# Routed attention: weighted sums with the probabilities moving, and denominators from products with ones

## The chip, the cores and the metric

The kernel runs on one core of one Trainium2 chip. The metric is the device time of one execution in microseconds (us), the median of the runs shown.

## What is computed

The program is a two-layer decoder. The change lies in the attention of layer 1, over 64 columns (sequence positions) of 128 tokens each, with 16 heads of 8 features. The part of the reference that matters:

```python
attn_logits = jnp.einsum('hbsd,hbtd->hbst', q, k) * scale
attn_logits = attn_logits + _cope(q, attn_logits, pos_emb)   # routed positions
attn = jax.nn.softmax(attn_logits, axis=-1)
out = jnp.einsum('hbst,hbtd->hbsd', attn, v)
out = out.transpose(2, 1, 0, 3).reshape(S, B, D_MODEL)
return out @ Wo + bo
```

The change concerns the last three lines: the division by the softmax's denominator, the weighted sum over the values, and the product with `Wo`.

## The kernel before

`phase_cope` holds this attention (tag `at`). Its engines run one loop, written out once per engine, over the 64 columns in groups of four; 128 tokens lie on the 128 partitions. One step of the loop (`main`) works on several columns at once, each at another stage: `after` gets its gates, `nxt` its positions and tables, `here` its routing on VectorE and its logits, `last` its maximum, exponentials and transposes, `before` its weighted sums, `oldest` its division, output product and residual. `front` spreads the loading, normalizing and projecting of the next group over the four steps.

TensorE's order in a step is fixed: `mix(last)` (L1846), `positions(nxt)` (L1817), for `oldest` a transpose of the divided result (L1863), `tables(nxt)` (L1827), for `oldest` the product with `wo` (L1868), `gates(after)` (L1808), for `before` the weighted sums (L1878), for `last` the transposes of the probabilities (L1888), and `products(here)` (L1835 and L1839). The gates, the positions, the tables and the transposes share the two halves of the PSUM tile `pa`, which ScalarE empties (L1926, L1934, L1942, L1988); the semaphores `a_ready` and `a_used` hand them over. Each float32 product appears in the profile as two MATMUL instructions, a transpose as one.

ScalarE's order in a step: `place`, positions, the copy of the transposed result `ot` (L1970), the copies of the tables (L1942), the tanh of the gates (L1926), the integer halves (L1949, L1950), 16 exponentials (L1981), and the four copies of the transposed probabilities `prt` (L1988). The transposes L1888 wait until all 16 exponentials are done (`exp_done`).

VectorE's step is the routing: six predicated copies (L2095) with the bit masks for them (L2056), between which stand `divide(oldest)` (L2062, L2064), `largest(last)` (L2081) and `finish(oldest)` (L2075, which waits for `wo_ready`). At the start of the routing a small copy (L2090) fills column 0 of the table. The values `va` are written once per group of four (L2033).

The weighted sum of a head multiplies with the transposed probabilities `prt` as the stationary operand and 9 moving columns: 8 features and a column of ones, whose sum is the denominator:

```python
for h in range(AH):
    sums = pe.matmul(pz[:, h * (AD + 1):(h + 1) * (AD + 1)], prt[:, h, :],
                     va[:, before[2], before[1], h, :], start=True, stop=True)
```

So the result stands with tokens on partitions; `divide` takes 16 reciprocals per token and multiplies, TensorE transposes the result (L1863), ScalarE copies it (L1970), and L1868 multiplies with `wo`.

Of the kernel before, what the change touches and what calls it, by code (L numbers as in the profile page):

```python
# [6 lines left out]
ALU = mybir.AluOpType  # L7
ACT = mybir.ActivationFunctionType
# [8 lines left out]
P = 128  # L17
A, S, D = 128, 64, 128
TOK = A * S
T = 4  # L20
# [1569 lines left out]
def phase_cope(nc, w, x, ys, out, const, route):  # L1590
# [13 lines left out]
    HG = 4  # L1604
# [6 lines left out]
    with Phase(nc, "at") as ph:  # L1611
# [17 lines left out]
        kz = ph.sb("kz", [D, 2, HG, GT])  # L1629
        va = ph.sb("va", [P, 2, T, AH, AD + 1])  # L1630
        th = ph.sb("th", [P, AH, P])
# [8 lines left out]
        prt = ph.sb("prt", [P, AH, P])  # L1640
        rec = ph.sb("rec", [P, AH])
        o = ph.sb("o", [P, D])
        ot = ph.sb("ot", [D, P])
# [5 lines left out]
        stored = [ph.sem("stored0"), ph.sem("stored1")]  # L1649
        s = ph.sems("w_loaded", "w_ready", "x_used", "y_used", "xb_done", "stats_done", "rstd_done", "normed", "m_ready", "m_kept",  # L1650
                    "v_added", "a_ready", "a_used", "tanh_done", "kept", "rounded", "th_used", "sh_done",
                    "low_ready", "place_done", "routed", "mixed", "at_ready",
                    "max_done", "exp_done", "o_ready", "o_done", "ot_ready", "ot_kept", "wo_ready", "added")
        src, dst = column_groups(x), column_groups(out)
# [36 lines left out]
        def count(c, more):  # L1691

            return c[0] * T + (c[1] + more)
# [41 lines left out]
        def _(pool):  # L1735
            pool.sem_inc(s["xb_done"], 2)
            pool.memset(va[:, :, :, :, :].rearrange("p j t h d -> p (j t h) d")[:, :, AD:AD + 1], 1.0)
            pool.drain()
            pool.wait_ge(s["w_loaded"], 16 * len(loads))

# [32 lines left out]
        def _(pe):  # L1773
# [82 lines left out]
            def main(here, nxt, after, last, before, oldest):  # L1856
# [4 lines left out]
                if oldest:  # L1861
                    pe.wait_ge(s["o_done"], count(oldest, 1))
                    pe.transpose(pz[:, 0:P], o[:, :], const["ident"]).then_inc(s["ot_ready"], 1)  # L1863
                if nxt:
                    tables(nxt, use_of("t", here, nxt, after))
                if oldest:
                    pe.wait_ge(s["ot_kept"], count(oldest, 1))
                    pe.matmul(pz[:, P:2 * P], ot[:, :], wo[:, :], start=True, stop=True).then_inc(s["wo_ready"], 1)  # L1868
                if after:
                    gates(after, use_of("k", here, nxt, after))  # L1870
                if before:

                    pe.wait_ge(s["a_used"], use_of("t", here, nxt, after, last) + 2)

                    pe.wait_ge(s["added"], count(before, 1))
                    pe.wait_ge(s["v_added"], before[0] + 2)
                    for h in range(AH):
                        sums = pe.matmul(pz[:, h * (AD + 1):(h + 1) * (AD + 1)], prt[:, h, :],  # L1878
                                         va[:, before[2], before[1], h, :], start=True, stop=True)
                    sums.then_inc(s["o_ready"], 1)  # L1880
                if last:
# [15 lines left out]
        def _(act):  # L1897
# [40 lines left out]
            def tables(c, base):  # L1938

                for n in range(NG):  # L1940
                    act.wait_ge(s["a_ready"], base + (NG + n + 1))
                    act.activation(tab[:, c[1] % 2, n * HG:(n + 1) * HG, 1:W],  # L1942
                                   pa[:, n % 2].rearrange("p (h q) -> p h q", h=HG), ACT.Copy).then_inc(s["a_used"], 1)
                act.drain().then_inc(s["kept"], 1)

# [14 lines left out]
            def main(here, nxt, after, last, before, oldest):  # L1960
# [5 lines left out]
                if nxt:  # L1966
                    positions(nxt, use_of("t", here, nxt, after))
                if oldest:
                    act.wait_ge(s["ot_ready"], count(oldest, 1))
                    act.activation(ot[:, :], pz[:, 0:P], ACT.Copy).then_inc(s["ot_kept"], 1)  # L1970
                if nxt:
# [23 lines left out]
        def _(dve):  # L1995
# [17 lines left out]
            def front(g, gs, half, k):  # L2013
# [17 lines left out]
                if k == 3:  # L2031
                    dve.wait_ge(s["m_ready"], g * 4 + 4)
                    dve.tensor_tensor(va[:, gs].rearrange("p t h d -> p (t h) d")[:, :, 0:AD],  # L2033
                                      pm[:, :].rearrange("p (k d) -> p k d", d=AD),
                                      bv[:, :, :].rearrange("p t (h d) -> p (t h) d", h=AH), ALU.add)
                    dve.drain().then_inc(s["v_added"], 1)
# [21 lines left out]
            def divide(c):  # L2058

                dve.wait_ge(s["o_ready"], count(c, 2))  # L2060
                got = pz[:, 0:AH * (AD + 1)].rearrange("p (h d) -> p h d", h=AH)
                dve.reciprocal(rec[:, :], got[:, :, AD])  # L2062
                dve.drain()
                dve.tensor_tensor(o[:, :].rearrange("p (h d) -> p h d", h=AH), got[:, :, 0:AD],  # L2064
                                  rec[:, :].rearrange("p (h o) -> p h o", o=1).broadcast_to((P, AH, AD)), ALU.mult)
                dve.drain().then_inc(s["o_done"], 1)
# [17 lines left out]
            def main(here, nxt, after, last, before, oldest):  # L2084
                if nxt:
                    round_gates(nxt)
                if here:
                    c = here[1] % 2
                    dve.wait_ge(s["kept"], count(here, 1))
                    dve.tensor_copy(tab[:, c, :, 0:1], tab[:, c, :, 1:2])  # L2090
                    bits(c, NB)
# [196 lines left out]
```

## Time and profile before

| what | value |
|---|---|
| median of 3 runs | 5181.11 us (5170.9 to 5184.77) |
| the profiled execution | 5158.15 us, of which the span is 5156.4 us |
| busy in the span | PE 82%, PEld 56%, DVE 69%, ACT 50%, POOL 25% |
| first weighted sums (L1878) of the attention | 2032.96 us after the span's start |
| last ones | 4245.12 us |

PE is TensorE's matmuls, PEld its weight loads, DVE VectorE, ACT ScalarE, POOL GpSimd. Busy shares over the span mix several phases; what this change touches lies between about 1871 us and 4260 us. A matmul's busy time counts it while it passes through the array, so a busy PE is not PE at its peak. "Granted clock" is the share of TensorE's full clock that it was given in a stretch: 1.00 is 2.4 GHz, 0.50 is 1.2 GHz.

### The profile page before, as it was taken

To read this page: it belongs to the slowest core of one execution; us is meant where nothing else is said; L and a number is where in the kernel's file an instruction comes from. 1 tells how busy PE (TensorE), PEld (TensorE's weight loads), DVE (VectorE), ACT (ScalarE), POOL (GpSimd) and SP (SyncE) were. 2 spreads that over 40 slices of the span, in tenths; PEclk is the share of its full clock that TensorE was granted. 3 is DMA by queue.
4 is the path that set the end of the run, shared out by engine and by line. 5 is a ranking of instruction groups with operands and counts; after the bars stand their busy time and mean duration, and the time that the engine had idled before them with its cause. 6 is when DMAs were issued, how large, how long until landed. Compare 5 with 4: busy or idle time off the path is not lost. (4 is left out here: it accounts for less than half of the span.)

```text
span 5156.4 us, 66430 instructions
## 1 busy us (share of the span) xinstructions
PE 4218.5 (82%) x18848; PEld 2908.0 (56%) x18913; DVE 3564.1 (69%) x5612; ACT 2571.9 (50%) x5063; POOL 1295.6 (25%) x1071
## 2 busy tenths in 40 slices
PE   2699997778785968999999999999999986776259
PEld 1233333777555954555656555555556566776258
DVE  5899996444433428888888888888988873444733
ACT  2667665444224745555555555555555543442025
POOL 1277774111272011111111100111111001111543
PEclk9899998777777977776777776777777776776579
DMA  1000001000112220000000000000000002100222
GB/s 40 0 0 0 0 0 60 23 26 24 43 61 60 68 63 5 9 9 5 9 9 9 9 6 8 9 9 5 9 9 9 3 3 75 31 24 26 72 84 68
DMA packets 146444, 126.81 MB, mean 25 GB/s; under 512 B 20138, under 2 KB 129595, under 8 KB 145476
## 3 DMA queue, kind: packets, MB, share of 16 engines
q1 hardware_dynamic: 132388, 94.04, 6.1%
q0 software_dynamic: 13824, 29.98, 1.9%
q8 instruction: 108, 1.77, 0.1%
q14 instruction: 124, 1.02, 0.1%
HBM read 77.47 MB, written 47.01 MB: 24 GB/s over the span
## 5 line engine op out<-in xcount | busy, mean ns | idle before, releaser
L2095 DVE COPY_PREDICATED at_tab<-at_bit,at_tab 128x1040 f32<-128x1040 int16 (+5 forms) x384 | 838.7, 2184 | 36.7
L1878 PEld LDWEIGHTS at_pz<-at_va,at_prt 128*128 128x128 f32 x2048 | 439.9, 330 | 112.3 <-issue 95.5
L480 POOL TENSOR_TENSOR sc_drive<-sc_num,sc_wx 128x1024 f32<-128x1024 f32 x128 | 457.0, 3571 | 179.5 <-DVE sc_wx L499 111.3
L1878 PE MATMUL at_pz<-at_va,at_prt 128*128 128x9 f32 x2048 | 445.7, 362 | 21.0 <-issue 12.6
L1934 ACT ACTIVATE at_vint<-at_pa,at_cols 128x512 int32<-128x512 f32 x256 | 174.4, 687 | 366.0 <-PE at_pa L1817 364.0
L915 DVE SCALAR_TENSOR_TENSOR m_cm<-m_pq,m_dm 128x512 f32<-128x512 f32 x128 | 88.5, 691 | 327.8 <-ACT m_dm L785 191.3
L1808 PE MATMUL at_pa<-at_qz,at_kf 32*128 32x512 f32 x512 | 292.3, 1028 | 25.1 <-ACT at_th L1926 24.9
L504 DVE TENSOR_TENSOR_SCAN sc_h<-sc_decay,sc_drive 128x1024 f32<-128x1024 f32 x128 | 291.8, 2280 | 5.5 <-POOL sc_drive L480 5.5
L1763 POOL TENSOR_TENSOR at_xb<-at_x_in,at_bo 128x512 f32<-128x512 f32 x16 | 40.6, 2539 | 956.2 <-DVEq L2076 956.1
L1817 PEld LDWEIGHTS at_pa<-at_tri,at_th 128*128 128x128 f32 x2048 | 246.8, 194 | 58.9 <-issue 30.2
L1981 ACT ACTIVATE at_pr<-at_at,at_mx 128x128 f32<-128x128 f32 x1024 | 270.9, 415 | 15.7 <-DVEq L2082 9.0
L1817 PE MATMUL at_pa<-at_tri,at_th 128*128 128x128 f32 x2048 | 254.0, 281 | 19.4 <-ACT at_vint L1934 13.8
L1514 ACT ACTIVATE f_hid<-f_pf,f_ws 128x128 f32<-128x128 f32 x840 | 240.0, 368 | 46.0 <-PE f_pf L1467 45.8
L1888 PE MATMUL at_pa<-all_ident,at_pr 128*128 128x128 f32 x1024 | 239.0, 424 | 25.8 <-ACT at_pr L1981 25.7
L1846 PE MATMUL at_at<-at_step,all_ident 128*128 128x512 f32 x512 | 257.5, 650 | 0.7 <-issue 0.7
L396 PE MATMUL sc_kin<-sk_delta,sc_near 128*128 (+1 forms) x512 | 249.5, 610 | 7.1 <-ACTq L441 5.8
L382 PE MATMUL sc_py<-sc_hc,all_ident 128*128 128x512 f32 x512 | 247.3, 605 | 8.9 <-ACT L_xn_t L454 6.8
L1827 PE MATMUL at_pa<-at_pos,at_qf 32*128 32x512 f32 x512 | 253.2, 679 | 0.0
L1749 POOL DMA_INDIRECT at_yt<-ys,at_from_row x136 | 238.1, 1751 | 49.9 <-issue 49.9
L1926 ACT ACTIVATE at_th<-at_pa 128x512 f32<-128x512 f32 x256 | 143.8, 596 | 202.3 <-PE at_pa L1808 199.3
L2056 DVE TENSOR_SCALAR at_bit<-at_sh 128x1040 int16<-128x1040 int16 (+5 forms) x384 | 241.7, 629 | 0.0
L1839 PE MATMUL at_at<-at_tab,all_ident 128*128 128x512 f32 x512 | 240.4, 613 | 1.4 <-DVEq L2100 1.4
(315 smaller groups left out, 8971.4 us busy)
## 6 DMA issues: line engine op xcount, KB each, us to landing
f_xr<-xs SPq DMA_DIRECT2D x76, 129.0 KB, 2.0
f_xr<-xs SPq DMA_DIRECT2D x140, 64.0 KB, 1.7
ys<-f_yo SPq DMA_DIRECT2D x136, 64.0 KB, 1.6
m_c_in<-in_ctx SPq DMA_DIRECT2D x32, 256.0 KB, 3.4
x<-m_xo SPq DMA_DIRECT2D x32, 256.0 KB, 2.2
r_x_in<-x SPq DMA_DIRECT2D x32, 256.0 KB, 2.6
W_wt<-in_l0f_cat SPq DMA_DIRECT2D x1, 4624.0 KB
W_wt<-in_l1f_cat SPq DMA_DIRECT2D x1, 4624.0 KB
```

Of the source, the lines that this page charges most:

```text
L382: last = pe.matmul(py[:, cols], const["ident"], hc[:, n % 2, cols], start=(n == 0), stop=(n == N - 1))
L396: last = pe.matmul(kin[:, cols], near[:, n, :], delta[:, bass.ds(c * CH + q * HALF, HALF)], start=False, stop=True, skip_group_check=True)
L480: pool.tensor_tensor(drive[:, s], num[:, s], wx[:, s], ALU.mult).then_inc(drive_done, 1)
L504: dve.tensor_tensor_scan(h[:, :], decay[:, n % 2], drive[:, n % 2], 0.0, ALU.mult, ALU.add)
L1808: pe.matmul(pa[:, n % 2].rearrange("p (h q) -> p h q", h=HG), kf[own, c[2], tok_of(c)], qz[own, c[2], :, tok_of(c)], start=True, stop=True ...
L1817: last = pe.matmul(pa[:, n % 2, h * P:(h + 1) * P], th[:, n * HG + h, :], tri[:, :], start=True, stop=True)
L1827: pe.matmul(pa[:, n % 2], qf[own, c[2], tok_of(c)], pos[own, n * HG * P:(n + 1) * HG * P], start=True, stop=True).then_inc(s["a_ready"], 1)
L1846: last = pe.matmul(at[:, n * HG:(n + 1) * HG, :], const["ident"], step[:, n * HG:(n + 1) * HG, :], start=False, stop=True, skip_group_chec ...
L1878: sums = pe.matmul(pz[:, h * (AD + 1):(h + 1) * (AD + 1)], prt[:, h, :], va[:, before[2], before[1], h, :], start=True, stop=True)
L1981: exps = act.activation(pr[:, c, h, :], at[:, h, :], ACT.Exp, bias=mx[:, c, h:h + 1])
L2056: dve.tensor_scalar(bit[:, k % 2, :, 0:n], sh[:, c, :, 0:n], 2 << k, None, ALU.bitwise_and)
L2095: dve.copy_predicated(tab[:, c, :, 0:n], bit[:, k % 2, :, 0:n], tab[:, c, :, 1 << k:W])
```

## The change

The operands of the weighted sums trade places. For head `n * 4 + h` the stationary operand becomes a block of 32 columns of `va`, which is zero except for the 8 columns of that head; the moving operand becomes `prt` of the head, 128 columns. Four heads are accumulated into one band of 32 partitions of `pz`, so the result stands with features on partitions, already transposed. A second set of 16 such products, with a constant `one` in place of `va`, gives every feature's row its denominator. `divide` takes the reciprocal of a whole 128 x 128 tile out of PSUM and multiplies into `ot`. The transpose L1863 and the copy L1970 go, and the product with `wo` moves ahead of the tables. The copy into column 0 of the table moves from VectorE (L2090) to ScalarE. `va` is widened and cleared by GpSimd, and written by four instructions in place of one.

```diff
-        va = ph.sb("va", [P, 2, T, AH, AD + 1])
+        va = ph.sb("va", [P, 2, T, AH, HG * AD])
-        rec = ph.sb("rec", [P, AH])
-        o = ph.sb("o", [P, D])
+        o = ph.sb("o", [D, P])
+        one = ph.sb("one", [P, HG, HG * AD])
...
-            pool.memset(va[:, :, :, :, :].rearrange("p j t h d -> p (j t h) d")[:, :, AD:AD + 1], 1.0)
+            pool.memset(va[:, :, :, :, :].rearrange("p j t h d -> p (j t h d)"), 0.0)
+            pool.memset(one[:, :, :].rearrange("p h d -> p (h d)"), 0.0)
             pool.drain()
+            for h in range(HG):
+                pool.memset(one[:, h, h * AD:(h + 1) * AD], 1.0)
+            pool.drain().then_inc(s["va_clear"], 1)
...
                 if oldest:
                     pe.wait_ge(s["o_done"], count(oldest, 1))
-                    pe.transpose(pz[:, 0:P], o[:, :], const["ident"]).then_inc(s["ot_ready"], 1)
+                    pe.matmul(pz[:, P:2 * P], ot[:, :], wo[:, :], start=True, stop=True).then_inc(s["wo_ready"], 1)
                 if nxt:
                     tables(nxt, use_of("t", here, nxt, after))
-                if oldest:
-                    pe.wait_ge(s["ot_kept"], count(oldest, 1))
-                    pe.matmul(pz[:, P:2 * P], ot[:, :], wo[:, :], start=True, stop=True).then_inc(s["wo_ready"], 1)
...
-                    for h in range(AH):
-                        sums = pe.matmul(pz[:, h * (AD + 1):(h + 1) * (AD + 1)], prt[:, h, :],
-                                         va[:, before[2], before[1], h, :], start=True, stop=True)
-                    sums.then_inc(s["o_ready"], 1)
+                    for h in range(HG):
+                        for n in range(NG):
+                            out_t = pe.matmul(pz[n * 32:n * 32 + 32, 0:P], va[:, before[2], before[1], n * HG + h, :],
+                                              prt[:, n * HG + h, :], start=(h == 0), stop=(h == HG - 1),
+                                              skip_group_check=True)
+                    for h in range(HG):
+                        for n in range(NG):
+                            out_t = pe.matmul(pz[n * 32:n * 32 + 32, P:2 * P], one[:, h, :], prt[:, n * HG + h, :],
+                                              start=(h == 0), stop=(h == HG - 1), skip_group_check=True)
+                    out_t.then_inc(s["o_ready"], 1)
...
# ScalarE, end of tables(c)
+                act.drain()
+                act.activation(tab[:, c[1] % 2, :, 0:1], tab[:, c[1] % 2, :, 1:2], ACT.Copy)
                 act.drain().then_inc(s["kept"], 1)
...
-                if oldest:
-                    act.wait_ge(s["ot_ready"], count(oldest, 1))
-                    act.activation(ot[:, :], pz[:, 0:P], ACT.Copy).then_inc(s["ot_kept"], 1)
...
# VectorE, values of a group
-                    dve.tensor_tensor(va[:, gs].rearrange("p t h d -> p (t h) d")[:, :, 0:AD],
-                                      pm[:, :].rearrange("p (k d) -> p k d", d=AD),
-                                      bv[:, :, :].rearrange("p t (h d) -> p (t h) d", h=AH), ALU.add)
+                    dve.wait_ge(s["va_clear"], 1)
+                    for h in range(HG):
+                        dve.tensor_tensor(
+                            va[:, gs].rearrange("p t (n h) d -> p h (t n) d", h=HG)[:, h, :, h * AD:(h + 1) * AD],
+                            pm[:, :].rearrange("p (n h d) -> p h n d", h=HG, d=AD)[:, h],
+                            bv[:, :, :].rearrange("p t (n h d) -> p h (t n) d", h=HG, d=AD)[:, h], ALU.add)
...
# VectorE, divide(c)
-                got = pz[:, 0:AH * (AD + 1)].rearrange("p (h d) -> p h d", h=AH)
-                dve.reciprocal(rec[:, :], got[:, :, AD])
+                dve.reciprocal(o[:, :], pz[:, P:2 * P])
                 dve.drain()
-                dve.tensor_tensor(o[:, :].rearrange("p (h d) -> p h d", h=AH), got[:, :, 0:AD],
-                                  rec[:, :].rearrange("p (h o) -> p h o", o=1).broadcast_to((P, AH, AD)), ALU.mult)
+                dve.tensor_tensor(ot[:, :], pz[:, 0:P], o[:, :], ALU.mult)
...
# VectorE, start of the routing
-                    dve.tensor_copy(tab[:, c, :, 0:1], tab[:, c, :, 1:2])
```

## Rows read from the trace of the kernel before

**Rows 1.** Busy times by stretch: attention phase, two single columns; PEclk is the granted clock.

```profile
core 0: us, PE busy (x) PEld busy (x) DVE busy (x) ACT busy (x) POOL busy (x), PEclk, DMA share, GB/s
...
2100.00:4150.00 2050.00, 1920.05 (x7217) 1199.92 (x7217) 1766.86 (x1588) 1138.07 (x2199) 273.84 (x197) 0.73 0.03 8
...
3069.26:3103.54 34.28, 33.27 (x124) 20.46 (x123) 31.88 (x39) 18.18 (x37) 15.85 (x13) 0.70 0.04 12
...
3328.91:3361.13 32.22, 31.52 (x124) 20.09 (x123) 30.13 (x25) 18.40 (x37) 0.00 (x0) 0.76 0.00 1
```

**Rows 2.** Timeline of one column, in order of time: start, us, engine, line, [idle before <-releaser].

```profile
3069.26 7.00 PE L1878 MATMUL at_pz<-at_va,at_prt 128*128 128x9 f32 x32
...
3072.26 4.23 ACT L1981 ACTIVATE at_pr<-at_at,at_mx 128x128 f32<-128x128 f32 x16
...
3076.62 3.77 PE L1888 MATMUL at_pa<-all_ident,at_pr 128*128 128x128 f32 x16 [0.36 <-ACT at_pr L1981]
...
3080.32 2.09 PE L1835 MATMUL at_at<-at_kz,at_qf 32*128 32x512 f32 x8
...
3082.33 3.72 PE L1839 MATMUL at_at<-at_tab,all_ident 128*128 128x512 f32 x8
...
3089.33 3.89 PE L1817 MATMUL at_pa<-at_tri,at_th 128*128 128x128 f32 x32
...
3093.05 0.27 PE L1863 MATMUL at_pz<-all_ident,at_o 128*128 128x128 f32 x1
...
3094.02 0.28 ACT L1970 ACTIVATE at_ot<-at_pz 128x128 f32<-128x128 f32 x1
...
3097.57 0.80 PE L1868 MATMUL at_pz<-at_wo,at_ot 128*128 128x128 f32 x2
...
3097.68 0.60 ACT L1942 ACTIVATE at_tab<-at_pa 128x512 f32<-128x512 f32 x1 [0.87 <-PE at_pa L1827]
...
3098.30 2.10 PE L1808 MATMUL at_pa<-at_qz,at_kf 32*128 32x512 f32 x4
...
3100.41 1.09 ACT L1926 ACTIVATE at_th<-at_pa 128x512 f32<-128x512 f32 x2 [2.13 <-PE at_pa L1808]
```

**Rows 3.** Waits in the attention phase, 2100 to 4150 us: us in total, times, longest.

```profile
DVE at_mx L2081 <- PE at_at L1846: 102.6, 14, 8.3
...
DVE at_xo L2075 <- PE at_pz L1868: 54.9, 32, 3.6
```

**Rows 4.** Busy times by stretch: three parts of the first column.

```profile
3069.26:3082.40 13.14, 12.78 (x58) 10.49 (x57) 12.14 (x13) 10.78 (x25) 0.00 (x0) 0.50 0.01 2
...
3082.40:3093.25 10.85, 10.85 (x50) 6.78 (x49) 9.91 (x20) 2.58 (x4) 7.09 (x8) 1.00 0.02 6
...
3093.25:3097.57 4.32, 4.32 (x9) 1.17 (x8) 4.13 (x4) 2.75 (x5) 3.41 (x4) 0.83 0.10 30
```

**Rows 5.** Groups of instructions by form, whole span: busy us, mean ns.

```profile
L2062 DVE RECIPROCAL at_rec<-at_pz 128x16 f32<-128x16 f32 x64 | 16.5, 257 | 19.7 <-PE at_pz L1878 13.1 <-issue 2.6
...
L1390 DVE RECIPROCAL R_gate<-r_share 128x64 f32<-128x64 f32 x1 | 0.6, 553 | 0.1
...
L2064 DVE TENSOR_TENSOR at_o<-at_pz,at_rec 128x128 f32<-128x128 f32 x64 | 18.7, 292 | 4.8
...
L2033 DVE TENSOR_TENSOR at_va<-at_pm,at_bv 128x512 f32<-128x512 f32 x16 | 11.1, 692 | 18.2 <-PE at_pm L1795 15.2 <-issue 2.9
...
L1737 POOL MEMSET at_va<- 128x128 f32 x1 | 0.3, 327 | 282.4 <-POOLq L51 282.4
...
L802 POOL MEMSET m_cv<- 128x32 f32 x2 | 0.3, 153 | 216.3 <-POOLq L51 216.3
...
L1745 POOL COPY at_from_row<-R_row 128x4 int32<-128x4 int32 x6 | 2.1, 358 | 11.8 <-DMA at_tri<-in_at_tri 11.8
```

**Rows 6.** Groups of instructions on ScalarE and VectorE, attention phase: busy us, mean ns.

```profile
L1950 ACT ACTIVATE at_sh<-at_vint 128x16 int16<-128x16 int16 x56 | 14.5, 259 | 0.0
...
L2090 DVE COPY at_tab<-at_tab 128x16 f32<-128x16 f32 x57 | 10.3, 182 | 7.3 <-issue 1.2
```

More of the change, by code:

```diff
@@ L1649, in phase_cope @@
         stored = [ph.sem("stored0"), ph.sem("stored1")]
-        s = ph.sems("w_loaded", "w_ready", "x_used", "y_used", "xb_done", "stats_done", "rstd_done", "normed", "m_ready", "m_kept",
+        s = ph.sems("w_loaded", "w_ready", "va_clear", "x_used", "y_used", "xb_done", "stats_done", "rstd_done", "normed", "m_ready", "m_kept",
                     "v_added", "a_ready", "a_used", "tanh_done", "kept", "rounded", "th_used", "sh_done",
                     "low_ready", "place_done", "routed", "mixed", "at_ready",
-                    "max_done", "exp_done", "o_ready", "o_done", "ot_ready", "ot_kept", "wo_ready", "added")
+                    "max_done", "exp_done", "o_ready", "o_done", "wo_ready", "added")
         src, dst = column_groups(x), column_groups(out)
```

## Prediction

> **What bounds the kernel now.** I read the attention phase first as a whole. Over its steady 2050 us TensorE is busy for 1920 us and VectorE for 1767 us, with a granted clock of 0.73 on the mean [rows 1]. Two engines that full can each be the bound, so the order of waits decides. VectorE waits for TensorE, 102.6 us before the maximum and 54.9 us before the residual [rows 3]; no wait of that size runs the other way. VectorE is the follower, and the length of a column is TensorE's.
>
> Then one column in order of time [rows 2]. Its sums start at 3069.26 and take 7.00 us. ScalarE meanwhile finishes the tanh, the integer halves and the 16 exponentials, which run from 3072.26 to 3076.49. The transposes follow at 3076.62, after a wait of 0.36 us that ScalarE ended. This is the row that matters most here: between the start of the sums and the transposes lie 7.36 us, and they are ScalarE's as well as TensorE's. The sums are hidden under ScalarE's chain with 0.36 us to spare. A shorter block of sums gains nothing; one longer than 7.36 us costs all its excess.
>
> Last the clock. From the sums through the transposes to L1835 it is 0.50; when L1835 ends, with its row bands at work together, it rises, stays at 1.00 through L1839, L1846 and L1817, and falls again among the tables L1827, of which one band runs at a time (0.83 on the mean of that stretch) [rows 4]. Columns with the same instructions come in two lengths, 34.28 us at a mean clock of 0.70 and 32.22 us at 0.76 [rows 1]: the difference of 2.06 us goes with the clock.
>
> **The sums.** 32 matmul instructions with 9 moving columns go; they took 7.00 / 32 = 0.219 us each at clock 0.50, the pace of loading 128 stationary columns [rows 2, 4]. In their place come 32 products, so 64 instructions, each with 128 moving columns. L1817 has that moving size: 3.89 / 32 = 0.12 us each at clock 1.00 [rows 2, 4]. At half clock I take 0.219 us, the measured pace for passing 128 columns, so in single file 64 x 0.219 = 14.0 us, or 64 x 0.12 = 7.8 us if the clock were up.
>
> Whether they go in single file is the question. Each writes one of four bands of 32 partitions, and four neighbours in the order write different bands. No row shows products split by output band. The nearest is L1835, split into four bands of input rows: its 8 instructions took 2.09 us at clock 0.50, where the 8 full-height ones of L1839, of the same moving size, took 3.72 us at full clock, which is about 7.4 us at half: 3.5 at once [rows 2, 4]. Taken over, the sums last 14.0 / 3.5 = 4.0 us, inside the 7.36 us. From 14.0 / 7.36 = 1.9 at once on they cost nothing. I take 4.0 us, price zero; the other end is single file, +6.6 us a column.
>
> The only source on output bands is the Trainium skill, "TensorE: Matmul & The Clock Gate", Part 3 (Packing small matmuls): three column tiles of 32 outputs ran 2.38 times as fast as one after another. My estimate from that page is 14.0 / 2.38 = 5.9 us, hidden as well; that measurement was not float32 with 128 columns, and no run here shows it.
>
> **TensorE's other steps.** The transpose L1863 takes about 0.2 us at the end of the positions; the product with `wo` takes its place, two instructions of 0.12 us [rows 2]: nothing. It waits for `divide`, which VectorE does early in its routing. At the old place the product goes: it started at 3097.57 and the gates at 3098.30, so 0.73 us [rows 2]. How much of it is kept? The second pair of gates' instructions can't move, as it needs the bank that the last copy of a table frees at 3097.68 + 0.60 = 3098.28. The first can, and then its tanh no longer stands in front of the second's. The two together take 1.09 us, one 0.60 (the copy L1942 has its size) [rows 2], so the second starts 0.49 us sooner, and through the two banks the third and fourth too. I take 0.45 us a column, between 0 (all is given back) and 0.73 (all is kept). About 60 of the 64 columns have all stages: 60 x 0.45 = 27 us.
>
> **ScalarE.** The copy L1970 of 0.28 us goes, at 3094.02, where it stood between two users of `pa`; the new copy of 128 x 16 takes 0.26 us as L1950 does, plus a drain of some 0.1 us [rows 2, 6]. It stands behind the last table copy, ahead of the first tanh, which is queued behind it. ScalarE idles 2.13 us there for the gates [rows 2], still about 1.4 us when they start sooner: nothing. Without that cover it would be 0.36 x 60 = 22 us. VectorE gets `kept` later by as much, but a whole column ahead of its use.
>
> **VectorE.** The reciprocal grows from 16 to 128 elements. Its price rises from 257 ns at 16 to 553 ns at 64, 6.2 ns an element, so 0.95 us at 128: +0.69 us [rows 5]. The multiplication keeps its size. The copy L2090 saves 0.18 us [rows 6]. Writing `va` becomes four instructions of 128 x 128, at 0.29 us as L2064, for one of 0.69: +0.48 us a group, +0.12 a column [rows 5]. Together +0.63 us a column, 40 us over all 64. The cover is VectorE's waits: 157.5 us in 57 columns, 2.8 us each [rows 3]. The 54.9 us before the residual go by themselves, since the product with `wo` now comes some 4.5 us earlier; what is late next is the maximum, where VectorE waits the rest. If it were the bound, the 40 us would show in full.
>
> **Start.** GpSimd clears 4096 elements a partition. From 153 ns at 32 and 327 ns at 128, 1.8 ns an element, that is 7.5 us, with the small ones some 8.5 us; it stood idle for 11.8 us there for the weights [rows 5], so the first gather is not later. No DMA is added; the store of a group starts a little sooner.
>
> **The clock.** The product with `wo` adds two full-array instructions at the end of the stretch at full clock, where a transpose stood, and the short kind of column is the one that keeps its clock through the tables. I let a tenth of the 60 columns go from 34.28 to 32.22 us: 6 x 2.06 = 12 us; the ends are none and all (124 us).
>
> **Sum.** 27 + 12 = 39 us off the profiled execution's 5158.15 us, 5119 us. The median of the runs shown lies 23 us above that execution, so I forecast 5181 - 39 = 5142 us for the median. With 0.2 to 0.73 us a column and none to a third of the columns changing kind, this case spans 12 to 85 us, so 5096 to 5169 us.
>
> **Rivals.**
> *Single file, slower.* If products to different output bands don't run together, the sums take 14.0 us at half clock, since one band at a time didn't hold the clock in L1827 [rows 4]. Then 14.0 - 7.36 = 6.6 us come onto TensorE's path, less 0.45: 60 x 6.2 = 370 us, 5551 us. It decides below 1.9 at once. For it: no row has such products, and where the array was split by rows each band wrote a PSUM bank of its own, while here all four write one. Against it: the row bands of L1835.
> *The clock carries over.* Denser sums could raise the clock for the transposes and L1835. L1835 at full clock would save 1.0 us of its 2.09, and the transposes perhaps 0.9 of 3.77 before ScalarE's copies limit them: 1.9 x 60 = 114 us more, 5028 us. Against it: TensorE then idles some 3 us until the exponentials are done.
> *The gain is given back.* The 0.45 us only moves L1839 nearer to the rise of the clock, and runs part of it at half clock, or the tip goes the other way in some columns: 5181 us. For it: the two lengths of columns with the same instructions [rows 1] show that where the clock changes can cost more than the gain.
>
> **Chances.** Hidden sums and earlier gates 0.64; the clock carries over 0.07; given back 0.13; single file 0.16. The range leaves out single file and most of the carried clock, and takes in the rest: 5080 to 5195 us. About 0.3% (15 us) is what a measurement of this kernel can tell from no change. Faster by more: nearly all of the first case and the second, 0.69. Within: the third and a sliver of the first, 0.14. Slower: single file and a little besides, 0.17.
>
> **What would show it.** Sums of about 4 us with the transposes still about 7.4 us after their start, and a wait for the exponentials of some 3 us: the first step. Reciprocals of about 0.95 us and no wait before the residual: VectorE. Gates directly behind the tables and columns some 0.45 us shorter: the gain. Sums of 7.8 or 14 us with the exponentials long done would make the prediction wrong, and so would a VectorE that no longer waits for the maximum.

## The result and the profile after

The changed kernel took 5106.14 us (median of 4 runs, 5093.64 to 5108.65) beside 5176.0 us for the kernel before (4 runs): a ratio of 0.986, 95% interval 0.9839 to 0.9881, so some 70 us faster. Timed again beside later experiments it gave 0.9901 (0.9875 to 0.9927), some 47 us. Differences of 0.3 to 0.4 points between experiments timed apart therefore prove little, and the two values are the base for what follows. The forecast was 5142 us, 39 us faster than the 5181 us on record then: direction and range held, the size was too small.

One column after the change, in order of time (start, us, engine, line, what ended the idle time before it):

```profile
3048.92 1.93 PE L1880 MATMUL at_pz<-at_prt,at_va 128*32 128x128 f32 x32
...
3050.63 1.93 PE L1885 MATMUL at_pz<-at_prt,at_one 128*32 128x128 f32 x32
...
3051.91 4.23 ACT L1987 ACTIVATE at_pr<-at_at,at_mx 128x128 f32<-128x128 f32 x16
...
3056.28 3.51 PE L1895 MATMUL at_pa<-all_ident,at_pr 128*128 128x128 f32 x16 [3.72 <-ACT at_pr L1987]
...
3071.60 0.39 PE L1867 MATMUL at_pz<-at_wo,at_ot 128*128 128x128 f32 x2
...
3071.91 3.55 PE L1831 MATMUL at_pa<-at_pos,at_qf 32*128 32x512 f32 x8
...
3075.53 4.58 PE L1812 MATMUL at_pa<-at_qz,at_kf 32*128 32x512 f32 x8
```

The two sums, 32 products in 64 instructions, take 1.71 + 1.93 = 3.64 us, the transposes still start 7.36 us after the first of them, and 3.72 us of that is now a wait for the exponentials. The `wo` product stands behind the positions, and the gates follow the tables directly. All this is as forecast.

Groups of instructions by form, whole span, to set against [rows 5, 6]:

```profile
L2070 DVE RECIPROCAL at_o<-at_pz 128x128 f32<-128x128 f32 x64 | 61.3, 957 | 12.2 <-PE at_pz L1885 5.7 <-issue 3.2
...
L1952 ACT ACTIVATE at_tab<-at_tab 128x16 f32<-128x16 f32 x64 | 14.9, 234 | 5.4
...
L2041 DVE TENSOR_TENSOR at_va<-at_pm,at_bv 128x128 f32<-128x128 f32 x64 | 14.1, 283 | 19.3 <-PE at_pm L1799 15.2 <-issue 4.1
...
L1737 POOL MEMSET at_va<- 128x4096 f32 x1 | 3.5, 3511 | 283.4 <-POOLq L51 283.4
```

Busy times and granted clock from 2100 to 4150 us (PE, PEld, DVE, ACT, POOL, clock), to set against [rows 1]:

```profile
2100.00:4150.00 2050.00, 1701.12 (x9202) 973.71 (x9190) 1863.17 (x1613) 1172.70 (x2269) 254.67 (x196) 0.80 0.03 8
```

Waits in the same stretch, to set against [rows 3] (us in total, times, longest; `PE at_pm L1788 <- DVEq L2035` means that TensorE waited at line 1788 for line 2035 of VectorE):

```profile
PE at_pa L1895 <- ACT at_pr L1987: 211.7, 59, 4.3
...
DVE at_mx L2088 <- PE at_at L1850: 48.3, 14, 5.4
...
PE at_pm L1788 <- DVEq L2035: 23.8, 11, 4.9
...
PE at_pz L1880 <- DVEq L2083: 13.9, 6, 3.2
...
PE at_pa L1821 <- DVEq L2051: 6.3, 6, 1.6
```

The kernel before had two waits of TensorE for VectorE of more than 1 us in that stretch:

```profile
PE at_pm L1784 <- DVEq L2029: 9.3, 6, 1.6
...
PE at_pz L1878 <- DVEq L2076: 3.4, 2, 1.8
```

The profile of the second timing of the changed kernel shows how far such sums differ between two executions:

```profile
DVE at_mx L2088 <- PE at_at L1850: 68.0, 14, 8.5
...
PE at_pm L1788 <- DVEq L2035: 30.2, 10, 4.9
...
PE at_pz L1880 <- DVEq L2083: 17.4, 6, 3.2
```

Three things stand out. VectorE is now the fuller engine: 1863 us, where TensorE has 1701. VectorE's 54.9 us of waiting for the `wo` product are gone, and its wait for the maximum is down from 102.6 to 48.3 or 68.0 us. And TensorE's waits for VectorE have grown: 23.8 or 30.2 us for the normalised rows (L2035; 9.3 before) and 13.9 or 17.4 us for the residual (L2083; 3.4 before).

### The profile page after: what moved, and what is told of

It is laid out like the page before. It is cut to its first block and busy times, and to the rows that moved or that the text cites. A ratio compares the mean times of both kernels' runs of the same rounds, so it can differ in the third digit from the quotient of the medians.

```text
span 5091.8 us, 70454 instructions
## 1 busy us (share of the span) xinstructions
PE 3923.4 (77%) x20832; PEld 2620.7 (51%) x20897; DVE 3608.5 (71%) x5596; ACT 2573.7 (51%) x5063; POOL 1284.6 (25%) x1076
## 5 line engine op out<-in xcount | busy, mean ns | idle before, releaser
L1895 PEld LDWEIGHTS at_pa<-all_ident,at_pr 128*128 128x128 f32 x1024 | 183.1, 211 | 279.1 <-issue 224.5
L1812 PE MATMUL at_pa<-at_qz,at_kf 32*128 32x512 f32 x512 | 317.9, 978 | 8.6 <-ACT at_th L1933 3.2
L1767 POOL TENSOR_TENSOR at_xb<-at_x_in,at_bo 128x512 f32<-128x512 f32 x16 | 42.9, 2684 | 914.7 <-DVEq L2083 914.6
L1831 PE MATMUL at_pa<-at_pos,at_qf 32*128 32x512 f32 x512 | 226.5, 649 | 5.4 <-ACT at_tab L1949 2.0
L1753 POOL DMA_INDIRECT at_yt<-ys,at_from_row x136 | 217.5, 1600 | 49.9 <-issue 49.9
L1467 PE MATMUL f_pf<-f_xt,f_ws 128*128 128x128 f32 x1680 | 227.8, 279 | 0.0
```

Of the source, the lines that this page charges most:

```text
L1467: last = pe.matmul(pf[:, u % 2, f // 2, f % 2 * P:f % 2 * P + P], ws[:, u % U, f * P:(f + 1) * P], xt[:, u % 2, :], start=True, stop=True)
L1812: pe.matmul(pa[:, n % 2].rearrange("p (h q) -> p h q", h=HG), kf[own, c[2], tok_of(c)], qz[own, c[2], :, tok_of(c)], start=True, stop=True ...
L1895: turned = pe.transpose(pa[:, hg % 2, h * P:(h + 1) * P], pr[:, c, hg * HG + h, :], const["ident"])
```

## The experiments

Each ratio is to the kernel before, timed on the same chip, with its 95% interval. The stretch is 2100 to 4150 us throughout. Code is shortened: `...` stands for what is left out. In the predictions of the runs, "after" is the changed kernel.

### The sums and the place of the product

The first four set two reasons for the gain against each other: the new place of the `wo` product, or the denser sums and the clock.

`e1_wo_back`: everything of the change except the place of the product.

```diff
-                if oldest:
-                    pe.wait_ge(s["o_done"], count(oldest, 1))
-                    pe.matmul(pz[:, P:2 * P], ot, wo, ...).then_inc(s["wo_ready"], 1)
                 if nxt:
                     tables(nxt, ...)
+                if oldest:
+                    pe.wait_ge(s["o_done"], count(oldest, 1))
+                    pe.matmul(pz[:, P:2 * P], ot, wo, ...).then_inc(s["wo_ready"], 1)
                 if after:
                     gates(after, ...)
```

> The changed kernel with one part undone: the product with wo stands behind the tables again, ahead of the gates; everything else stays. Two theories of the 70 us that the change saved. Place: most of it is the 0.84 us a column that the stretch from the tables to the gates became shorter, because nothing stands between them any more; then about 50 of the 70 us come back, ratio to the kernel before about 0.996. Density: most of it is TensorE's clock, raised by the denser sums, and the place itself is worth only the 0.3 to 0.45 us a column that I forecast; then 20 to 27 us come back, ratio about 0.991.

`e2_no_ones`: the second set of products left out, and with it the denominators; the reciprocal is taken of the value sums.

```diff
-                    for h in range(HG): for n in range(NG): ... one[:, h, :] ...
-                dve.reciprocal(o[:, :], pz[:, P:2 * P])
+                dve.reciprocal(o[:, :], pz[:, 0:P])
```

> The changed kernel without the second set of products; the reciprocal is taken of the value sums instead, so the denominators are left out and the output is not the reference's. The sums shrink from 3.6 to about 1.9 us, all of it under ScalarE's exponentials. Place: no change against the changed kernel, ratio 0.986. Density: half of the activity ahead of the exponentials is gone and the granted clock of the attention falls back from 0.80 towards 0.74; 25 to 40 us are lost, ratio 0.991 to 0.994.

`e3_ones_twice`: the second set issued twice.

> The changed kernel with the denominators' products issued twice, with the same result. The sums grow from 3.6 to about 5.4 us, still under the 7.36 us of ScalarE's chain. Place: no change, ratio 0.986. Density: more activity closer to the transposes keeps the clock up for them and for L1839; clock of the attention above 0.80, 30 to 60 us less, ratio 0.975 to 0.98. If the sums' length counted by itself, 1.8 us a column would be lost, 110 us, ratio 1.007.

`e4_band_order`: the two loops of both sets exchanged, so that neighbours write the same band.

```diff
-                    for h in range(HG):
-                        for n in range(NG):
+                    for n in range(NG):
+                        for h in range(HG):
```

> The changed kernel with the two loops of the sums exchanged: the four heads of one output band follow each other, so neighbouring products write the same band. If bands run together because neighbours in the order write different bands, the sums become single file: 14.0 us at half clock or 7.8 us at full clock for the 64 instructions, in place of 3.6, so 0.4 to 6.6 us beyond the 7.36 us of ScalarE's chain: ratio 0.99 to 1.06, most likely about 1.03. If the array sorts them by band whatever the order, sums of 3.6 us and ratio 0.986.

Measured: product put back 0.9987 (0.9967 to 1.0007); without the ones 0.989 (0.9861 to 0.992); ones twice 0.9903 (0.987 to 0.9936); band order 0.9882 (0.985 to 0.9915). With the product back nearly the whole gain is gone, more than either reason had allowed for, at a granted clock of 0.79; all that the change does besides is worth no more than 0.3 points. Leaving out half of the new products or adding half as many again changes nothing that can be told from the base, at clocks of 0.76 and 0.81; the 0.975 to 0.98 that density asked for with the ones twice did not come. The place is what counts; the density of the sums is not. The band order was expected at about 1.03 and lost nothing.

In the band order the clock of the stretch was highest of the four. Its row (columns as above), and two of its waits:

```profile
2100.00:4150.00 2050.00, 1821.78 (x9254) 1070.13 (x9254) 1859.84 (x1613) 1163.85 (x2261) 268.79 (x199) 0.84 0.03 8
```

```profile
PE at_pa L1895 <- ACT at_pr L1987: 64.1, 52, 2.1
...
PE at_pm L1788 <- DVEq L2035: 37.2, 14, 3.5
```

The sums are longer there (5.95 us in one column where they took 3.64, and the wait for the exponentials drops from 211.7 to 64.1 us) and still hidden. The transposes take 284 ns on the mean against 413 in the changed kernel and 424 before, so in this order the clock does carry over; yet the time is the same. TensorE now meets VectorE's normalised rows later than it could use them in all 14 groups. That pointed to VectorE.

### Whose wait it was

The move did two things: it cleared the stretch between tables and gates on TensorE, and it told VectorE earlier that it may add the residual. The next runs do one or the other.

`e5_recip32`: a shorter reciprocal.

```diff
-                dve.reciprocal(o[:, :], pz[:, P:2 * P])
+                dve.reciprocal(o[:, 0:32], pz[:, P:P + 32])
...
```

The product then uses these 32 for all 128 tokens; the reciprocals of the other 96 are left out.

> The changed kernel with the reciprocal over 32 of the 128 tokens and the product with those 32 broadcast; the reciprocals of the other 96 tokens are left out. VectorE has about 0.6 us less in every column (the reciprocal took 957 ns over 128 elements a lane), TensorE and ScalarE the same work as after. Two theories of where the gain of the change comes from. TensorE's gap: with the wo product ahead of the tables, nothing stands between tables and gates on TensorE, and VectorE has time to spare; then VectorE's 0.6 us buys nothing, ratio 0.985 to 0.988 as after. VectorE's turn: VectorE no longer waits for the wo product (about 50 us of such waits in the attention phase of before, none in after), and what is left of its time now bounds part of the columns; then 0.3 to 0.6 us of 60 x 4 half or whole columns comes back as 15 to 35 us, ratio 0.980 to 0.983.

`e6_wo_twice`: TensorE's part alone, a spare product whose result the gates overwrite.

```diff
+                if oldest and after:
+                    pe.wait_ge(s["a_used"], use_of("k", here, nxt, after) + 1)
+                    pe.matmul(pa[:, 0, 0:P], ot, wo, start=True, stop=True)
                 if after:
                     gates(after, ...)
```

> The changed kernel with the wo product where the change put it and once more, result unused, between tables and gates where before had it. VectorE waits for nothing new: it adds the residual after the first product. TensorE pays the 0.3 to 0.7 us between tables and gates again, and the gates start that much later. TensorE's gap: most of the gain is gone, ratio 0.995 to 0.999. VectorE's turn: ratio 0.986 to 0.989, as after.

`e7_wo_told_late`: VectorE's part alone, told by the last product of the tables. That is somewhat earlier than the old place, which its prediction takes it for: there the `wo` product still stood behind the tables.

```diff
                         if k == NB - 3 and oldest:
+                            if nxt:
+                                dve.wait_ge(s["a_ready"], use_of("t", here, nxt, after) + 2 * NG)
                             finish(oldest)
```

> The changed kernel, but VectorE adds the residual only after the last product of the tables as well: the time at which before let it start. TensorE's and ScalarE's order is that of after, nothing stands between tables and gates. TensorE's gap: ratio 0.985 to 0.988, as after. VectorE's turn: VectorE's wait ahead of the residual comes back (about 40 to 50 us in the attention phase) and most of the gain goes, ratio 0.994 to 0.999.

`e8_before_recip`: the kernel before with a spare reciprocal of 112 elements in `divide`.

> The kernel before with one more reciprocal over 112 elements a lane from PSUM, result unused, ahead of its own: about 0.85 us more of VectorE in every column, everything else as before. TensorE's gap: VectorE's waits of before (about 2.6 us a column) take it, ratio 0.999 to 1.002. VectorE's turn: VectorE's waits in before come late in the column and are no cover for work ahead of them, so some of it shows: ratio 1.004 to 1.010.

Measured: shorter reciprocal 0.9858 (0.9832 to 0.9884); product twice 0.9895 (0.9868 to 0.9921); told late 0.992 (0.9896 to 0.9945); before with more reciprocal 0.9981 (0.9961 to 1.0001). The four split. The product twice came out near "VectorE's turn": put between tables and gates it costs little. The kernel before with more work on VectorE came out as "TensorE's gap", and the work is taken by its waits:

```profile
DVE at_mx L2083 <- PE at_at L1847: 58.8, 14, 7.2
...
DVE at_xo L2077 <- PE at_pz L1869: 43.6, 25, 2.5
```

The maximum's wait is 58.8 us in place of 102.6, the residual's 43.6 in place of 54.9. The shorter reciprocal gains nothing against the base of 0.986 and 0.4 points against that of 0.9901, so it decides nothing. Told late lies between the two ranges; it is 0.6 points above the one base and within the interval of the other. In the product twice TensorE waits ahead of the second gates in every column, as the next row shows (0.2 us in all in the changed kernel); yet 26.2 us of such waits are 0.35 points, 18 us, against the one base and nothing against the other.

```profile
PE at_pa L1812 <- ACT at_th L1936: 26.2, 58, 0.7
```

Three more runs, and the changed kernel beside the first of them, asked whether the two parts make up the whole loss of the product put back, and whether the later notice alone can.

`e13_twice_told_late`: both edits above together.

> The changed kernel with both costs of the old place and nothing else: the wo product once more, result unused, between tables and gates on TensorE, and VectorE told of the residual only after the last product of the tables. Alone the first gave 0.9895 and the second 0.992, 0.35 and 0.6 points over the changed kernel's 0.986; putting the product back gave 0.9987. If the two make up the whole loss and add: 0.995 to 0.997, and up to 0.999 if they lengthen each other. If something else of the old place costs as well (where the product reads and writes, what it stands behind): no more than 0.994, and the rest stays unnamed.

`e14_after_beside`: the changed kernel itself.

> The changed kernel as it is, timed beside the run above, as its base: 0.984 to 0.988.

`e15_told_by_second`: the spare product tells VectorE.

```diff
-                    pe.matmul(pz[:, P:2 * P], ot, wo, ...).then_inc(s["wo_ready"], 1)
+                    done = pe.matmul(pz[:, P:2 * P], ot, wo, ...)
+                    if not after:
+                        done.then_inc(s["wo_ready"], 1)
...
-                    pe.matmul(pa[:, 0, 0:P], ot, wo, ...)
+                    pe.matmul(pa[:, 0, 0:P], ot, wo, ...).then_inc(s["wo_ready"], 1)
```

> The changed kernel with the wo product in its new place, the spare second one (result unused) between tables and gates, and VectorE told of the residual by the second: the times on TensorE and VectorE are those of the product put back, but what is read and written stays that of the changed kernel. Told by the last tables instead, this kernel gave 0.9933; the product put back gave 0.9987. If VectorE's later notice and TensorE's stretch are the whole: 0.997 to 1.000, and VectorE's waits ahead of the residual some 45 to 50 us in the attention phase. If something else of the old place costs: 0.992 to 0.995.

`e16_told_by_gates`: TensorE as after, a still later notice.

```diff
                         if k == NB - 3 and oldest:
+                            if after:
+                                dve.wait_ge(s["a_ready"], use_of("k", here, nxt, after) + 1)
                             finish(oldest)
```

> The changed kernel with nothing between tables and gates, and VectorE told of the residual only by the first product of the gates, about 0.8 us later than in the run that told it by the last tables (0.992, with 30 us of VectorE's waits at the residual). If a wait of VectorE at that place costs by its length: VectorE's waits of 50 to 70 us and a ratio of 0.995 to 1.001. If it doesn't: 0.990 to 0.993.

Both edits together gave 0.9933 beside a base of 0.9901, so less than the whole loss: of the two answers it came out as "something else costs as well". The next run names it. With the notice moved on from the last tables to the spare product, nothing else changed, the ratio is 0.997, as forecast for the case that notice and stretch are the whole. What e13 lacked was then mostly the rest of the delay, though the two were timed apart. The last run leaves TensorE alone and gives the notice a little later than the old place did (63.1 us of waits where the product put back has 47.7): 0.9982.

The rows of VectorE's wait for TensorE ahead of the residual, for e1, e7, e13 and e15 in this order:

```profile
DVE at_xo L2082 <- PE at_pz L1869: 47.7, 26, 2.9
```

```profile
DVE at_xo L2082 <- PE at_pa L1831: 29.9, 15, 2.1
...
DVE at_xo L2082 <- PE at_pa L1812: 7.9, 21, 0.5
```

```profile
DVE at_xo L2085 <- PE at_pa L1831: 28.6, 14, 2.1
...
DVE at_xo L2085 <- PE at_pa L1812: 2.3, 7, 0.4
```

```profile
DVE at_xo L2087 <- PE at_pa L1874: 42.9, 18, 2.9
```

All kernels in order of that wait (us in the stretch), with TensorE's waits for VectorE added up (normalised rows, rounded gates and residual) and the ratio:

| kernel | product between tables and gates | VectorE waits at the residual | TensorE waits for VectorE | ratio (95%) |
|---|---|---|---|---|
| changed kernel | no | none | 44.0 and 49.1 | 0.986 (0.9839 to 0.9881), 0.9901 (0.9875 to 0.9927) |
| e6 product twice, told by the first | yes | none | 26.0 | 0.9895 (0.9868 to 0.9921) |
| e13 both, told by the last tables | yes | 28.6 + 2.3 | 51.0 | 0.9933 (0.9909 to 0.9958) |
| e7 told by the last tables | no | 29.9 + 7.9 | 49.0 | 0.992 (0.9896 to 0.9945) |
| e15 told by the spare product | yes | 42.9 | 46.9 | 0.997 (0.9955 to 0.9985) |
| e1 product put back | yes | 47.7 | 56.6 | 0.9987 (0.9967 to 1.0007) |
| before | yes | 54.9 [rows 3] | 12.9 | 1 |
| e16 told by the first gates | no | 63.1 | 83.3 | 0.9982 (0.9968 to 0.9995) |

Among the changed kernels the ratio rises with VectorE's wait, whether TensorE has a product between tables and gates or not (e13 and e7 lie within each other's intervals): the last experiment has nothing there and has lost the gain. Where the wait falls, and whom it delays, is seen in that run. VectorE's timeline in one column, then the waits:

```profile
3182.36 2.29 DVE L2088 TENSOR_REDUCE at_mx<-at_at 128x16 f32<-128x2048 f32 x1 [2.68 <-PE at_at L1850]
3184.77 2.41 DVE L2101 COPY_PREDICATED at_tab<-at_bit,at_tab 128x1936 f32<-128x1936 int16 x1
3187.07 0.68 DVE L2065 TENSOR_SCALAR at_bit<-at_sh 128x2000 int16<-128x2000 int16 x1
3191.10 0.29 DVE L2082 TENSOR_TENSOR at_xo<-at_pz,at_xb 128x128 f32<-128x128 f32 x1 [3.36 <-PE at_pa L1812]
```

```profile
DVE at_xo L2082 <- PE at_pa L1812: 63.1, 31, 4.2
...
PE at_pm L1788 <- DVEq L2035: 47.3, 14, 5.1
...
PE at_pa L1821 <- DVEq L2051: 22.3, 10, 4.7
```

It is the column in which TensorE has the next group's projections to do and comes late with the mix. VectorE waits for the mix, takes the maximum, works 3 us, and waits a second time, for the residual; 50.4 of the 63.1 us fall in this column of each group. Before the maximum there is no further wait for TensorE until the same column of the next group (14 waits in 57 columns), so VectorE is late by this second wait in the following columns, until TensorE stands waiting for it: 83.3 us in all where the changed kernel has 44.0 and 49.1. With a product between tables and gates the same is seen, 26.0 us when VectorE is told early (e6) and 46.9 to 56.6 when it is told late (e13, e15, e1). In e7 no more of such waits is found than in the changed kernel, so the way of its small loss is not shown.

The bookkeeping of VectorE over 56 columns (from its fifth maximum of the phase to the sixty-first) agrees. The rows are of before, the changed kernel and e16, with VectorE's busy time third:

```profile
2123.41:4141.15 2017.74, 1889.55 (x7083) 1180.16 (x7082) 1738.62 (x1563) 1119.29 (x2162) 272.81 (x196) 0.73 0.03 8
...
2123.35:4082.65 1959.30, 1635.38 (x8843) 936.04 (x8842) 1777.45 (x1548) 1123.25 (x2164) 254.67 (x196) 0.80 0.03 8
...
2141.84:4154.19 2012.35, 1653.84 (x8851) 947.54 (x8850) 1777.96 (x1548) 1127.28 (x2167) 271.56 (x196) 0.79 0.03 8
```

Its waits for TensorE in these columns are 155.2, 48.3 and 106.9 us, and the rest, 124 to 134 us, is short gaps. The change puts 39 us of work on VectorE and takes 107 us of waits off it, and the 56 columns are 58 us shorter (41 us in the changed kernel's second profile, which has 68.0 us of waits). The late notice puts 59 us of waits back, and they are 53 us longer again.

### How close the two engines run

`e9_spare_early`: a spare reciprocal ahead of the maximum; `e10_spare_late`: the same behind it.

```diff
 def divide(c):
+                dve.reciprocal(spare[:, :], pz[:, P:2 * P])      # e9 only
                 dve.reciprocal(o[:, :], pz[:, P:2 * P])
...
 def finish(c):
...
+                dve.reciprocal(spare[:, :], pz[:, P:2 * P])      # e10 only
                 dve.tensor_tensor(xo[...], pz[:, P:2 * P], xb[...], ALU.add)
```

> The changed kernel with its reciprocal (128 elements a lane from PSUM, 957 ns) issued twice ahead of the product, the first result unused: about 0.96 us more of VectorE in every column, ahead of the reduction to the maximum. Place: only what VectorE does or waits for between the maximum and the signal `mixed` delays TensorE's next mix; work ahead of the maximum is taken by the wait for the mix; ratio 0.985 to 0.988, as after. Balance: VectorE runs without a wait through three columns of four after the change and only waits for TensorE in the fourth (3.5 us a group of four columns); 3.8 us more a group is over that cover, so some of it shows; ratio 0.989 to 0.995.

> The changed kernel with the same spare reciprocal, result unused, directly ahead of the addition of the residual, so behind the maximum: again about 0.96 us more of VectorE in every column, at the place where it waited for the wo product before the change. Place: most of it shows, ratio 0.994 to 0.998, clearly above the run with the spare ahead of the maximum. Balance: the same time as that run within 0.3%, 0.989 to 0.995.

`e11_normed_early`: the normalising of the next group moved up; `e12_band_normed_early`: that and the band order.

```diff
-                if k == 1:
-                    dve.wait_ge(s["rstd_done"], g + 1)
-                    ln_apply(dve, xa, x_in[:, gs], mean_var, rstd)
...
+                if k == 1 and isinstance(g, int) and g == 0:
+                    normalise(g, gs)
...
+                        if k == NB - 2 and here[1] == 0 and not (...):
+                            normalise(here[0] + 1, 1 - here[2])
                         if k == NB - 2 and last:
                             largest(last)
```

`normalise` holds the lines taken out at `k == 1`, the start of the second column of a group; they now stand in the first column, but for the first group. The condition left out says: not in the last group.

> The changed kernel with VectorE's four normalising instructions for the next group (1.37 us, once in four columns) moved from the start of the second column into the first column, ahead of the maximum. VectorE's work is the same; TensorE no longer waits for the normalised rows (24 us in the attention phase of the changed kernel, 11 times, up to 4.9 us). If TensorE's wait on VectorE there is on the path that sets the end (Balance): 10 to 25 us faster than after, ratio 0.980 to 0.984. If VectorE's lateness is covered there: ratio 0.985 to 0.988.

> Both edits: the sums ordered by bands (loops over heads and bands exchanged, where the clock of the phase stood at 0.83 and TensorE waited 37 us for the normalised rows) and the normalising moved ahead. If those waits are what kept the higher clock from showing in the time: 25 to 40 us faster than after, ratio 0.978 to 0.982. If not: 0.985 to 0.989, as band order alone.

Measured: spare early 0.9939 (0.9926 to 0.9953); spare late 0.9968 (0.9955 to 0.9981); normalising early 0.9817 (0.9801 to 0.9833); with the band order 0.9788 (0.9772 to 0.9805), 5047.88 us beside 5160.02.

The spare reciprocal is 64 x 0.957 = 61 us of VectorE. Against a base of 0.988, the middle of its two values, it costs 0.6 points (30 us) ahead of the maximum and 0.9 points (45 us) behind it. Neither "Place" nor "Balance" is the whole: VectorE's work counts at both places, and more behind the maximum. The wait for the maximum takes part of what stands ahead of it (31.9 us are left of 48.3 or 68.0, the first row) and less of what stands behind it (52.7 us are left, the second). In the kernel before 0.85 us a column cost nothing, with 157.5 us of VectorE's waits as its cover; after the change the cover is 48.3 or 68.0 us.

```profile
DVE at_mx L2090 <- PE at_at L1851: 31.9, 13, 6.3
```

```profile
DVE at_mx L2090 <- PE at_at L1851: 52.7, 14, 7.1
```

With the normalising ahead of the maximum, TensorE's wait at L1788 is no longer among the waits of the stretch, and 0.6 points (33 us) are gained against the same middle with the same work. With the band order on top, VectorE's wait for the maximum is nearly gone:

```profile
DVE at_mx L2092 <- PE at_at L1850: 9.0, 10, 2.4
```

Another 13 us are gained by it, and that version beats both kernels.

## Why the prediction was right in direction and wrong in size

**The sums: right.** 4.0 us were forecast, 3.64 us measured, hidden behind ScalarE, with the wait for the exponentials as it was forecast; dropping half of them, or adding half as many again, moves nothing. The rival of the single file has no ground; even the band order, nearer to one, stays hidden. Its price was too high besides: with neighbours on one band an instruction took 0.13 us at a granted clock of 0.52 (the last rows of this document), not the 0.219 us that was taken over from loading 128 columns, so no run shows the 14.0 us.

**VectorE and "what bounds the kernel now": the step that failed.** The text called VectorE "the follower", let "the length of a column" be TensorE's, and let the 54.9 us before the residual "go by themselves" at a price of nothing, as mere cover for the longer reciprocal. That was the term left at zero, and the runs give it most of the gain: with VectorE told late, and nothing else changed, the ratio goes back from 0.986 and 0.9901 to 0.9982, some 42 to 63 us, with a notice a little later than the old place gave. The reason given, that no wait of that size ran the other way, was true of the rows and did not bear the weight: TensorE waited 9.3 us at L1784 for VectorE in the kernel before, small and easily passed over; a late VectorE reaches TensorE there, some columns after its own wait. The added work of VectorE, +0.63 us a column, was called covered. That was right in the kernel before, where 0.85 us more cost nothing. In the changed kernel it is right in part at most: the wait for the maximum fell by 35 to 54 us with it, but 0.96 us more then cost 0.6 to 0.9 points, and whether 0.6 us less gives anything back is left open by the two bases.

The Trainium skill, "Perfetto Trace Analysis", section Identifying the Most-Contended Engine, calls the engine with the highest occupancy the most contended one, and would have TensorE judged by the share of its peak that it computes, or by the busy share of its weight loads, instead of its matmuls' busy time. The trace agrees: by the loads TensorE has 1200 of 2050 us and VectorE 1767 [rows 1], and the time that was won was VectorE's.

**TensorE's other steps: right on the engine, too large in the time.** Forecast 27 us of the total 39, from gates 0.45 us sooner. The 0.45 us is there: `e6_wo_twice` makes TensorE wait 26.2 us in 58 columns when the product stands in between. In the time it is worth 0 to 18 us, by the one base or the other.

**The clock: wrong as a term.** 12 us were forecast from columns that change their kind. The clock of the phase did rise, from 0.73 to 0.80, but with the product put back it is 0.79 and the gain is gone, and at 0.84 in the band order nothing more is won. Only when TensorE's wait for the normalised rows is gone does the band order show a little (0.9788 beside 0.9817). The rival "the clock carries over" did not come about in the changed kernel: the sums stand at 0.50 as before (the first row of the last section), and the transposes take 413 ns for 424. In the band order they are shorter, as that rival had it, and the time is not.

**Start and ScalarE: right.** The clearing of `va` took 3.51 us, not 7.5, and is hidden (the first sums start at 2033.33 us, 2032.96 before); the new copy took 0.234 us for 0.26.

That the direction was right, and the size not further off, is luck: two terms that are not there in that size (27 and 12 us) stood in for one that was left out. What stays open: the exact size of the gain, 47 to 70 us by two measurements, and how much of TensorE's stretch is in it. That the early notice alone would help the kernel before, with its longer sums, was not run.

## What to carry to other kernels

A wait on an engine that seems to follow is not free because the engine has other waits: ask which engine's work is queued behind it and whether any later wait can absorb it. A wait behind the last point where the follower meets the leader is carried on until the leader stands still, here as a small wait in another column. When two engines are both nearly full (here 1920 and 1767 of 2050 us), test each with a little spare work ahead of and behind their meeting point before pricing a move.

## What the runs showed of the hardware

Products to different output bands run together when neighbours in the order write different bands: 32 float32 products of 128 x 32 with 128 moving columns, 64 instructions, took 3.64 us in the column above, 0.057 us each, at a granted clock of 0.50, as this row of the changed kernel shows. Before, 32 instructions took 7.00 us at the same clock [rows 2, 4].

```profile
3048.92:3052.56 3.64, 3.64 (x65) 2.96 (x64) 3.52 (x2) 3.38 (x7) 0.00 (x0) 0.50 0.00 0
```

The order matters: with neighbours on one band the first 29 instructions alone took 3.78 us, 0.130 us each, at a clock of 0.52, so 2.3 times as long:

```profile
3086.50 3.78 PE L1880 MATMUL at_pz<-at_prt,at_va 128*32 128x128 f32 x29 [1.22 <-ACT at_th L1933]
```

```profile
3086.50:3090.28 3.78, 3.78 (x34) 3.21 (x36) 3.77 (x3) 3.68 (x11) 2.94 (x2) 0.52 0.12 37
```

The Trainium skill, "TensorE: Matmul & The Clock Gate", Part 3, gives 2.38 times for three column tiles. The 2.3 times here lie near it, but they compare two orders of the same products on four bands.

A reciprocal from PSUM costs by its elements: 257 ns at 16 [rows 5], 358 ns at 32 (e5), 957 ns at 128 (changed kernel), some 6.2 ns an element.
